# Another order of VectorE's work in the last three tiles of a routed feed-forward kernel

## The chip, the cores and the metric

One core of a Trainium2 chip runs the whole kernel: TensorE (PE), VectorE (DVE), ScalarE (ACT), GpSimd (POOL) and the DMA queues, the main ones of which SyncE (SP) and POOL start. The metric is the device time of one execution in microseconds; the number shown for a kernel is the median of its runs. The profiled execution has a span (first to last instruction of the trace) and a time of its own, which is a little longer.

## The reference

`x` has 4 sequences of 512 tokens of width 256. The first layer is an attention by correlation (16 lags, chosen by FFT). The second layer, the one that the change touches, is a feed-forward network with 4 experts of which each token takes 2:

```python
x = x + xattn(layernorm(x), ctx, ctx)
xf = layernorm(x).reshape(-1, 256)
topk_vals, topk_idx = top_k(xf @ wr + br, 2)
gates = softmax(topk_vals)
h = gelu(einsum('nd,edh->enh', xf, w1) + b1)        # w1: 4 x 256 x 1024
y = einsum('enh,ehd->end', h, w2) + b2              # w2: 4 x 1024 x 256
c = gelu(b1) @ w2 + b2                              # per expert
out = x + sum over the 2 experts of gate * (y_sel - c_sel + c.sum(experts))
```

All is float32.

## The kernel before

The token rows are first scattered into one region per expert (`rows_by_expert`). After that the kernel walks over tiles of rows of one expert: 16 whole tiles of 256 rows (tiles 0 to 15, `ND` = 16) and then 3 half tiles of 128 rows (tiles 16, 17 and 18, `NT` = 19). A table in SBUF (`tile_table`) says which expert a tile has; an engine that needs it loads it into a register first (the TENSOR_LOAD rows of an engine's order).

Every float32 product is made from a rounded high part and a low part, which is why the names end in `hi` and `lo`. For a tile `t` the steps are:

- SP loads the rows, PE transposes them (L1357), ACT makes the high part of x (`split_x`, L600), DVE the low part (`split_x`, L969 for a half tile). ACT makes the high part of the expert's w1 (`split_w1`, L591, two copies) and DVE its low part `w1lo` (`split_w1`, L1004, two subtractions).
- `up(t)` on PE (L1378 and L1379 for half tiles, 32 matmuls): x times w1, in four PSUM banks of two hidden chunks each. In a half tile the high and low parts of x stand side by side in one 256-wide operand, so that each bank holds two partial results per chunk, which DVE adds (`add_halves`, a TENSOR_REDUCE on L982, four of them). ACT applies the GELU (L623, two for each bank) and rounds the result (`hidden_hi`, L610); DVE subtracts (`split_h`, `hidden_lo`, L991, four of them).
- `down(t)` on PE (L1399 to L1401, 24 matmuls for a half tile): the hidden parts times w2. PE's order is written out: `up(t)`, then `down(t-1)`, then `up(t+1)`; after the last `up(18)` come `down(17)` and `down(18)`.
- DVE adds a row (`shift_y`, `y_shifted`, L1013). POOL multiplies by the gate (`y_gated`, L455), makes a one-column step that carries its waits (`wait_step`, L463) and starts an indirect DMA that adds the rows to the output (L464). `take_in` and `pass_meta` on DVE are small copies of the rows' token numbers and gates (L1022, L1031, L1032).

Each engine runs its own list in order; semaphores order the engines among each other. The waits that matter here:

```python
# PE, up(t):       pe.wait_ge(s_xlo, t + 1); pe.wait_ge(s_w1lo, 2 * t + 2)
#   t > 16, bank q:  pe.wait_ge(s_sum, KF * (t - 1 - ND) + h // 2 + 1)   # sums of the half tile before
# PE, down(t), bank q: pe.wait_ge(s_hlo, KF * t + h // 2 + 1)
# ACT, split_w1(t): s_h, s_w1lo of t - 2, s_gelu of t - 1; it stands behind the GELUs of tile t - 1
# ACT, gelus(t), bank q: s_sum of that bank, s_hlo of the tile before
# DVE, pass_meta(t): s_add, all of the output additions of tile t - 2
# POOL, add_rows(t): before its first DMA, s_add of all of tile t - 1
```

In the kernel before, DVE's `tile(t)` for a half tile does: `take_in` and `split_x` of tile t+1, `add_halves(t)`, `split_h(t)`, `split_w1(t+1)`, `shift_y(t-1)`, `pass_meta(t)`. The last one has no next tile and does `shift_y(17)` before `split_h(18)`.

Of the kernel before, what the change touches and what calls it, by code (L numbers as in the profile page):

```python
# [20 lines left out]
HC = H // P  # L21
# [3 lines left out]
NS = TS // P  # L25
# [3 lines left out]
ND = 2 * N // TS  # L29
NT = ND + E - 1  # L30
# [27 lines left out]
def xattn_ffn_kernel(nc, x, ctx_in, wq, wk, wv, wo, w1, b1, w2, b2, wr, br, consts, out):  # L58
    with ExitStack() as stack:
# [10 lines left out]
        def sem(name):  # L70
            return stack.enter_context(nc.semaphore(name))
# [15 lines left out]
        def chunks(t):  # L87

            return NS * ND + t - ND if isinstance(t, int) and t > ND else NS * t

        def slots(t):

            return range(1 if isinstance(t, int) and t >= ND else NS)

        def y_bank(t, s):

            return YB + ((t - ND) % NS if isinstance(t, int) and t >= ND else s)
# [117 lines left out]
        def log_bank(b):  # L215
# [34 lines left out]
        s_b1c, s_h, s_gelu, s_hhi, s_hlo, s_f2 = [sem(n) for n in  # L250
            ("b1_tile_ready", "hidden_sums", "gelu_ready", "hidden_hi_ready", "hidden_lo_ready", "expert_out")]
# [13 lines left out]
        KF = HC // 2  # L265

        def in_pairs(eng, tile, first, last):

            pairs = (last + 1 - first) // 2
            with eng.Fori(0, pairs) as j:  # L270
                for k in range(2):
                    t0 = first + k
                    tile(2 * j + t0, t0 % 2, j + t0 // 2)
            if (last + 1 - first) % 2:
                tile(last, last % 2, last // 2)
# [442 lines left out]
        def _(dve):  # L718
# [247 lines left out]
            def split_x(t, r):  # L966
                dve.wait_ge(s_xhi, t + 1)
                if len(slots(t)) < NS:
                    v.tensor_tensor(xhi[:, r, :, P:TS], ps[:, XT, :].rearrange("p (c n) -> p c n", c=DC)[:, :, 0:P],  # L969
                                    xhi[:, r, :, 0:P].bitcast(F32), ALU.subtract).then_inc(s_xlo, 1)  # L970
                    return
                v.tensor_tensor(xlo[:, r, :, :].rearrange("p c n -> p (c n)"), ps[:, XT, :],
                                xhi[:, r, :, :].rearrange("p c n -> p (c n)").bitcast(F32), ALU.subtract).then_inc(s_xlo, 1)

            def add_halves(t):

                dve.wait_ge(s_gelu, HC * t)
                dve.wait_ge(s_hlo, KF * t)
                for q in range(KF):
                    dve.wait_ge(s_h, HC * t + 2 * q + 2)  # L980
                    both = ps[:, HB + q, :].rearrange("p (h a n) -> p h n a", h=2, a=2)
                    v.tensor_reduce(hs[:, 2 * q:2 * q + 2, P:TS], both, X, ALU.add).then_inc(s_sum, 1)  # L982

            def split_h(t, r, early=False, qs=range(KF)):
                n = len(slots(t)) * P
                if not early:
                    dve.wait_ge(s_f2, chunks(t - 1))
                for q in qs:
                    two = slice(2 * q, 2 * q + 2)
                    dve.wait_ge(s_hhi, KF * t + q + 1)  # L990
                    v.tensor_tensor(hlo[:, r, two, 0:n], hs[:, two, 0:n], hhi[:, r, two, 0:n].bitcast(F32),  # L991
                                    ALU.subtract).then_inc(s_hlo, 1)

            def split_w1(t, r):

                if isinstance(t, int) and t == 0:
                    dve.wait_ge(s_table, 1)
                    dve.wait_ge(s_cross, 2 * B)
                if isinstance(t, int) and t == 1:
                    dve.wait_ge(s_dfull, use_of["front", B - 1, 3] + 1)  # L1000
                e = dve.value_load(table[0:1, 0, bass.ds(t, 1)], min_val=0, max_val=E - 1)
                dve.wait_ge(s_w1hi, 2 * t + 2)
                for c in range(DC):
                    v.tensor_tensor(w1lo[:, r, c, :], w1raw[:, bass.ds(e, 1), c, :].rearrange("p a h -> p (a h)"),  # L1004
                                    w1hi[:, r, c, :].bitcast(F32), ALU.subtract).then_inc(s_w1lo, 1)

            def shift_y(t, first=False):
                e = dve.value_load(table[0:1, 0, bass.ds(t, 1)], min_val=0, max_val=E - 1)
                for s in slots(t):
                    dve.wait_ge(s_f2, chunks(t) + s + 1)  # L1010
                    if not first:
                        dve.wait_ge(s_yg, chunks(t - 1) + s + 1)
                    v.tensor_tensor(yk[:, s, :], ps[:, y_bank(t, s), 0:D], kb[:, bass.ds(e, 1), :].rearrange("p a d -> p (a d)"),  # L1013
                                    ALU.add).then_inc(s_yk, 1)

            def take_in(t, r, turn, first=False):

                dve.wait_ge(s_xg[r], 16 * (turn + 1))
                if not first:
                    dve.wait_ge(s_meta, 2 * t - 2)  # L1020
                n = len(slots(t))
                v.tensor_copy(meta[:, r, 0:n, :], xg[:, r, 0:n, D:ROW]).then_inc(s_taken, 1)  # L1022

            def pass_meta(t, r, first=False):

                e = dve.value_load(table[0:1, 0, bass.ds(t, 1)], min_val=0, max_val=E - 1)
                dve.wait_ge(s_taken, t + 1)
                if not first:
                    dve.wait_ge(s_add, 16 * chunks(t - 1))
                n = len(slots(t))  # L1030
                v.tensor_copy(idt[:, r, 0:n, :], meta[:, r, 0:n, 0:1].bitcast(I32)).then_inc(s_meta, 1)  # L1031
                v.tensor_copy(gt[:, r, 0:n, :], meta[:, r, 0:n, bass.ds(e + 1, 1)]).then_inc(s_meta, 1)  # L1032

            def tile(t, r, turn, edge=None):
                if edge != "last":
                    take_in(t + 1, 1 - r, turn + r)
                    split_x(t + 1, 1 - r)
                if len(slots(t)) < NS:
                    add_halves(t)
                if edge == "last":  # L1040
                    shift_y(t - 1)
                split_h(t, r)
                if edge != "last":
                    split_w1(t + 1, 1 - r)
                    shift_y(t - 1)
                pass_meta(t, r)

            flat = "p e d -> p (e d)"

# [26 lines left out]
            for i in range(NI):  # L1076
                last = v.tensor_scalar(xn[:, 0, i, :], xn[:, 0, i, :], mv[:, i, 0:1], rstd[:, i, :], ALU.subtract, ALU.mult)
# [76 lines left out]
            pass_meta(3, 1)  # L1154
            dve.wait_ge(s_table, 2)
            tile(4, 0, 2)
            in_pairs(dve, tile, 5, ND - 2)
            for t in range(ND - 1, NT):
                tile(t, t % 2, t // 2, "last" if t == NT - 1 else None)
            shift_y(NT - 1)  # L1160


        @block.tensor
# [336 lines left out]
```

## Time and profile before

| what | value |
|---|---|
| median of 3 runs | 369.79 us (369.58 to 369.82) |
| the profiled execution, its own time | 369.89 us |
| its span | 367.9 us |
| PE busy in it | 344.8 us, 94% of the span |
| DVE busy | 252.2 us, 69% |
| ACT busy | 217.7 us, 59% |
| POOL busy | 167.1 us, 45% |

A busy share is a mean over all stages. The three half tiles fill the last 44 us of the span, from 324.4 us on, and the row of PE's granted clock falls below its highest tenth nowhere else than in the last four of the forty slices. Times in the rows are us from the span's start.

### The profile page before, as it was taken

How to read it: one execution, taken by the hardware profiler on the slowest of the kernel's cores; microseconds unless marked ns; L12 is line 12 of the kernel's file. 1: busy time of each engine (PE TensorE's matmuls, PEld its weight loads, DVE VectorE, ACT ScalarE, POOL GpSimd, SP SyncE). 2: the span in 40 equal slices, each digit the busy share in tenths (PEclk: the TensorE clock that was granted, in tenths of full speed). 3: DMA queues.
4: the chain of work that ended last, by engine and by line, in shares of the span. 5: the costliest groups of instructions: out<-in, count | busy, mean ns of one | idle time of the engine just before them, and what ended most of it. 6: DMA issues, size and time to landing. Idle time of an engine off the chain costs nothing.

```text
span 367.9 us, 8183 instructions
## 1 busy us (share of the span) xinstructions
PE 344.8 (94%) x2463; PEld 321.1 (87%) x2464; DVE 252.2 (69%) x657; ACT 217.7 (59%) x438; POOL 167.1 (45%) x216
## 2 busy tenths in 40 slices
PE   8899999999989999999989999999999999999660
PEld 7788688778779689999979999999999999999660
DVE  4565698779799878989965666656665665478530
ACT  1432666555426459999397667866686667856220
POOL 3490611746817147187555532454235523454331
PEclk9999999999999999999999999999999999999896
DMA  8962354345423553162353213331233113312200
GB/s 272 385 212 96 115 200 145 117 143 184 133 86 134 141 175 118 52 183 75 41 107 59 46 17 54 58 54 19 38 52 58 29 14 41 45 19 27 26 2 0
DMA packets 25819, 34.69 MB, mean 94 GB/s; under 512 B 2976, under 2 KB 22336, under 8 KB 25792
## 3 DMA queue, kind: packets, MB, share of 16 engines
q0 software_dynamic: 7664, 12.67, 17.0%
q1 hardware_dynamic: 13776, 17.48, 15.0%
q10 hardware_dynamic: 4352, 4.20, 4.0%
q8 instruction: 14, 0.23, 0.3%
q14 instruction: 13, 0.11, 0.1%
HBM read 22.17 MB, written 12.56 MB: 94 GB/s over the span
## 4 chain that ended last, share of the span: by engine, by line
PE 68%; DVE 10%; issue 6%; DMA 5%; POOL 4%; ACT 4%; DVEq 1%; SPq 1%; ACTq 0%; POOLq 0%
PE banks L1209 8%; PE banks L1399 7%; PE banks L1400 7%; PE banks L1401 7%; PE banks L1381 7%; PE banks L1382 7%; PE banks L1383 7%; PE banks L1184 3%; PE banks L1232 3%; PE banks L1378 2%; PE banks L1379 2%; ACT hidden L623 2%; PE banks L1357 2%; DVE w1lo L1004 1%; POOL rows_by_expert L418 1%
## 5 line engine op out<-in xcount | busy, mean ns | idle before, releaser
L1399 PE MATMUL banks<-w2hi,hidden_hi 128*128 x280 | 78.8, 282 | 1.5 <-DVE hidden_lo L991 1.2
L1400 PE MATMUL banks<-w2lo,hidden_hi 128*128 x280 | 79.1, 283 | 0.0
L1401 PE MATMUL banks<-w2hi,hidden_lo 128*128 x280 | 79.1, 282 | 0.0
L1381 PE MATMUL banks<-xhat_hi,w1hi 128*128 128x256 f32 x256 | 73.8, 288 | 1.5 <-DVE w1lo L1004 0.8
L991 DVE TENSOR_TENSOR hidden_lo<-hidden,hidden_hi 128x512 fp32r<-128x512 f32 (+1 forms) x76 | 48.3, 653 | 39.1 <-ACT hidden_hi L610 38.9
L1382 PE MATMUL banks<-xhat_lo,w1hi 128*128 128x256 f32 x256 | 72.4, 283 | 0.0
L1383 PE MATMUL banks<-xhat_hi,w1lo 128*128 128x256 f32 x256 | 72.4, 283 | 0.0
L455 POOL TENSOR_TENSOR y_gated<-y_shifted,gates_tile 128x256 f32<-128x256 f32 x35 | 32.4, 925 | 85.3 <-DVE y_shifted L1013 79.6
L464 POOL DMA_INDIRECT out<-y_gated,tokens_tile x35 | 56.6, 1616 | 16.3 <-issue 16.3
L623 ACT ACTIVATE hidden<-banks,b_tile 128x256 f32<-128x256 f32 x128 | 53.3, 467 | 17.2 <-PE banks L1383 10.5
L1399 PEld LDWEIGHTS banks<-w2hi,hidden_hi 128*128 128x128 f32 x280 | 53.2, 190 | 1.9 <-issue 1.9
L1401 PEld LDWEIGHTS banks<-w2hi,hidden_lo 128*128 128x128 f32 x280 | 52.6, 188 | 0.0
L1400 PEld LDWEIGHTS banks<-w2lo,hidden_hi 128*128 128x128 f32 x280 | 52.4, 187 | 0.0
L1381 PEld LDWEIGHTS banks<-xhat_hi,w1hi 128*128 128x128 f32 x256 | 49.0, 191 | 2.2 <-issue 1.0
L1382 PEld LDWEIGHTS banks<-xhat_lo,w1hi 128*128 128x128 f32 x256 | 49.1, 192 | 0.0
L1383 PEld LDWEIGHTS banks<-xhat_hi,w1lo 128*128 128x128 f32 x256 | 49.0, 191 | 0.0
L1004 DVE TENSOR_TENSOR w1lo<-w1raw,w1hi 128x1024 fp32r<-128x1024 f32 x38 | 45.3, 1233 | 4.6 <-issue 3.5
L610 ACT ACTIVATE hidden_hi<-hidden 128x512 fp32r<-128x512 f32 (+1 forms) x76 | 45.5, 598 | 3.6
L418 POOL DMA_INDIRECT rows_by_expert<-rows_ring,positions x32 | 34.9, 1089 | 22.1 <-DVE rows_ring L877 12.3
L591 ACT ACTIVATE w1hi<-w1raw 128x1024 fp32r x38 | 38.2, 1052 | 7.5 <-issue 5.4
L600 ACT ACTIVATE xhat_hi<-banks 128x512 fp32r<-128x512 f32 (+1 forms) x19 | 10.7, 561 | 28.7 <-PE banks L1357 28.7
L499 ACT ACTIVATE spectra<-banks 128x512 f32<-128x512 f32 x16 | 9.6, 598 | 22.7 <-PE banks L1184 22.7
(218 smaller groups left out, 650.1 us busy)
## 6 DMA issues: line engine op xcount, KB each, us to landing
rows_in<-rows_by_expert SPq DMA_DIRECT2D x16, 261.0 KB, 3.6
w1raw<-in_L_ffn_w POOLq DMA_DIRECT2D x4, 1024.0 KB, 6.2
w_stage<-in_L_ffn_w ACTq DMA_DIRECT2D x16, 256.0 KB, 2.8
x_ring<-in_x SPq DMA_DIRECT2D x4, 512.0 KB, 5.6
ctx_ring<-in_ctx SPq DMA_DIRECT2D x4, 512.0 KB, 4.7
residual_ring<-in_x SPq DMA_DIRECT2D x4, 512.0 KB, 7.3
out<-residual_ring SPq DMA_DIRECT2D x4, 512.0 KB, 2.6
rows_by_expert<-blank_row SPq DMA_DIRECT2D x6, 261.0 KB, 4.5
```

The lines of the kernel that those rows point to most:

```text
L418: pool.indirect_dma_start(out=rows[:, :], out_offset=bass.IndirectOffsetOnAxis(ap=pos[:, b, k, i:i + 1], axis=0), in_=pay[:, r, i, :], in_ ...
L464: pool.indirect_dma_start(out=out_rows, out_offset=bass.IndirectOffsetOnAxis(ap=idt[:, r, s, :], axis=0), in_=yg[:, r, s, :], in_offset=No ...
L610: nc_act(hhi[:, r, two, 0:n], hs[:, two, 0:n], ACT.Copy).then_inc(s_hhi, 1)
L623: nc_act(dst, src, ACT.Gelu, bias=b1c[:, r, h:h + 1]).then_inc(s_gelu, 1)
L991: v.tensor_tensor(hlo[:, r, two, 0:n], hs[:, two, 0:n], hhi[:, r, two, 0:n].bitcast(F32), ALU.subtract).then_inc(s_hlo, 1)
L1004: v.tensor_tensor(w1lo[:, r, c, :], w1raw[:, bass.ds(e, 1), c, :].rearrange("p a h -> p (a h)"), w1hi[:, r, c, :].bitcast(F32), ALU.subtra ...
L1381: mm(dst, w1hi[:, r, c, w], xhi[:, r, c, :], start=(c == 0), stop=False)
L1382: mm(dst, w1hi[:, r, c, w], xlo[:, r, c, :], start=False, stop=False)
L1383: last = mm(dst, w1lo[:, r, c, w], xhi[:, r, c, :], start=False, stop=(c == DC - 1))
L1399: mm(dst, hh, whi, start=(h == 0), stop=False)
L1400: mm(dst, hh, wlo, start=False, stop=False)
L1401: last = mm(dst, hl, whi, start=False, stop=(h == HC - 1))
```

## The change

DVE's work for the three half tiles is taken out of `tile` and written out in `half_tiles`. No instruction of compute is added or removed; the order on DVE alone changes, and the wait of `add_halves`, for all of the tile before at once, becomes one for each bank. For half tile 16 and 17 the low part of the next w1 now stands ahead of the additions. In tile 17 the low parts of its hidden values alternate bank by bank with the additions of tile 18; in tile 18 `shift_y(17)` moves behind the first of four low parts, and the token copies `pass_meta` of tiles 17 and 18 stand behind that alternation and behind the last low part.

```diff
-            def add_halves(t):
-                dve.wait_ge(s_gelu, HC * t)
-                dve.wait_ge(s_hlo, KF * t)
-                for q in range(KF):
+            def add_halves(t, qs=range(KF)):
+                for q in qs:
+                    if t == ND:
+                        dve.wait_ge(s_hlo, KF * (t - 1) + q + 1)
+                    dve.wait_ge(s_gelu, HC * (t - 1) + 2 * q + 2)
                     dve.wait_ge(s_h, HC * t + 2 * q + 2)
                     both = ps[:, HB + q, :].rearrange("p (h a n) -> p h n a", h=2, a=2)
                     v.tensor_reduce(hs[:, 2 * q:2 * q + 2, P:TS], both, X, ALU.add).then_inc(s_sum, 1)
...
+            def half_tiles():
+                first, second, third = range(ND, NT)
+                take_in(second, second % 2, second // 2)
+                split_x(second, second % 2)
+                split_w1(second, second % 2)
+                add_halves(first)
+                split_h(first, first % 2)
+                shift_y(first - 1)
+                pass_meta(first, first % 2)
+                take_in(third, third % 2, third // 2)
+                split_x(third, third % 2)
+                split_w1(third, third % 2)
+                add_halves(second)
+                shift_y(first)
+                for q in range(KF):
+                    split_h(second, second % 2, False, (q,))
+                    add_halves(third, (q,))
+                pass_meta(second, second % 2)
+                split_h(third, third % 2, False, range(0, 1))
+                shift_y(second)
+                split_h(third, third % 2, False, range(1, KF))
+                pass_meta(third, third % 2)
+                shift_y(third)
```

The first place is DVE's list in half tile 17, from the low part of x of tile 18 on (`w1lo` here is that of tile 18, `hidden` the sums of tile 17, `hidden_lo` its low parts). Before:

```order
L969 TENSOR_TENSOR xhat_hi<-banks,xhat_hi 128x2x128 [waits xhat_hi_ready]
L982 TENSOR_REDUCE hidden<-banks 128x2x128 [waits hidden_sums,hidden_lo_ready,gelu_ready]
L982 TENSOR_REDUCE hidden<-banks 128x2x128 [waits hidden_sums] x3
L991 TENSOR_TENSOR hidden_lo<-hidden,hidden_hi 128x2x128 [waits hidden_hi_ready,expert_out]
L991 TENSOR_TENSOR hidden_lo<-hidden,hidden_hi 128x2x128 [waits hidden_hi_ready] x3
L1001 TENSOR_LOAD tile_table
...
L1004 ISA [waits w1_hi_ready]
L1004 TENSOR_TENSOR w1lo<-w1raw,w1hi 128x1024
...
L1013 TENSOR_TENSOR y_shifted<-banks,row_shift 128x256
```

And now, with the line numbers of the changed file:

```order
L969 TENSOR_TENSOR xhat_hi<-banks,xhat_hi 128x2x128 [waits xhat_hi_ready]
L1002 TENSOR_LOAD tile_table
...
L1005 ISA [waits w1_hi_ready]
L1005 TENSOR_TENSOR w1lo<-w1raw,w1hi 128x1024
...
L983 TENSOR_REDUCE hidden<-banks 128x2x128 [waits hidden_sums,gelu_ready] x4
...
L1014 ISA [waits y_gated_ready,expert_out]
L1014 TENSOR_TENSOR y_shifted<-banks,row_shift 128x256
L992 TENSOR_TENSOR hidden_lo<-hidden,hidden_hi 128x2x128 [waits hidden_hi_ready,expert_out]
L983 TENSOR_REDUCE hidden<-banks 128x2x128 [waits hidden_sums,gelu_ready]
L992 TENSOR_TENSOR hidden_lo<-hidden,hidden_hi 128x2x128 [waits hidden_hi_ready,expert_out]
```

The two subtractions for w1 moved ahead of the four additions and the four low parts; the addition of the row moved ahead of the low parts; and the low parts now take turns with the additions of tile 18. The same move of `w1lo` ahead of additions is made in half tile 16.

The second place is the end of DVE's list, after the last addition of tile 18. Before, `pass_meta(17)` stood ahead of these rows' four additions:

```order
L1013 ISA [waits y_gated_ready,expert_out]
L1013 TENSOR_TENSOR y_shifted<-banks,row_shift 128x256
L991 TENSOR_TENSOR hidden_lo<-hidden,hidden_hi 128x2x128 [waits hidden_hi_ready,expert_out]
L991 TENSOR_TENSOR hidden_lo<-hidden,hidden_hi 128x2x128 [waits hidden_hi_ready] x3
...
L1031 COPY tokens_tile<-rows_meta 128x1 [waits added,meta_taken]
...
L1032 COPY gates_tile<-rows_meta 128x1
```

Now:

```order
L1032 COPY tokens_tile<-rows_meta 128x1 [waits added,meta_taken]
...
L1033 COPY gates_tile<-rows_meta 128x1
L992 TENSOR_TENSOR hidden_lo<-hidden,hidden_hi 128x2x128 [waits hidden_hi_ready,expert_out]
...
L1014 ISA [waits y_gated_ready,expert_out]
L1014 TENSOR_TENSOR y_shifted<-banks,row_shift 128x256
L992 TENSOR_TENSOR hidden_lo<-hidden,hidden_hi 128x2x128 [waits hidden_hi_ready,expert_out]
L992 TENSOR_TENSOR hidden_lo<-hidden,hidden_hi 128x2x128 [waits hidden_hi_ready] x2
```

The first low part of tile 18 no longer stands behind the row addition that waits for `down(17)`, but behind the token copies of tile 17, which wait for output additions.

## Rows read from the trace of the kernel before

**Rows 1.** The page, part 4: the chain that ended last, share by engine.

```profile
PE 68%; DVE 10%; issue 6%; DMA 5%; POOL 4%; ACT 4%; DVEq 1%; SPq 1%; ACTq 0%; POOLq 0%
```

**Rows 2.** Timeline of PE: start, us, engine, line, operation [idle before].

```profile
341.00 0.28 PE L1401 MATMUL banks<-w2hi,hidden_lo 128*128 x1
344.15 0.55 PE L1378 MATMUL banks<-xhat_hi,w1hi 128*128 128x256 f32 x1 [2.86 <-issue]
...
349.33 0.28 PE L1399 MATMUL banks<-w2hi,hidden_hi 128*128 x1
...
352.08 0.28 PE L1401 MATMUL banks<-w2hi,hidden_lo 128*128 x1
353.61 0.38 PE L1399 MATMUL banks<-w2hi,hidden_hi 128*128 x1 [1.24 <-DVE hidden_lo L991]
```

**Rows 3.** Windows, PE alone: stretch, us, busy (instructions), granted clock, DMA.

```profile
334.35:338.25 3.90, 3.90 (x33) 1.00 0.00 0
344.15:347.05 2.90, 2.90 (x13) 0.50 0.00 0
353.60:356.80 3.20, 3.13 (x24) 1.00 0.00 0
```

**Rows 4.** Timeline of DVE, half tiles 16 to 18.

```profile
325.66 0.42 DVE L969 TENSOR_TENSOR xhat_hi<-banks,xhat_hi 128x256 fp32r<-128x256 f32 x1
326.00 1.29 DVE L982 TENSOR_REDUCE hidden<-banks 128x256 f32<-128x512 f32 x2
...
331.89 2.36 DVE L1004 TENSOR_TENSOR w1lo<-w1raw,w1hi 128x1024 fp32r<-128x1024 f32 x2 [0.33 <-issue]
334.17 0.75 DVE L1013 TENSOR_TENSOR y_shifted<-banks,row_shift 128x256 f32<-128x256 f32 x2
...
341.69 2.36 DVE L1004 TENSOR_TENSOR w1lo<-w1raw,w1hi 128x1024 fp32r<-128x1024 f32 x2 [0.33 <-issue]
...
352.51 0.42 DVE L1013 TENSOR_TENSOR y_shifted<-banks,row_shift 128x256 f32<-128x256 f32 x1 [2.29 <-PE banks L1401]
352.86 1.86 DVE L991 TENSOR_TENSOR hidden_lo<-hidden,hidden_hi 128x256 fp32r<-128x256 f32 x4
...
356.88 0.42 DVE L1013 TENSOR_TENSOR y_shifted<-banks,row_shift 128x256 f32<-128x256 f32 x1 [2.04 <-PE banks L1401]
```

**Rows 5.** Timeline of ACT: w1 of tiles 17 and 18, GELUs of tile 16.

```profile
320.37 2.01 ACT L591 ACTIVATE w1hi<-w1raw 128x1024 fp32r x2
...
326.79 0.69 ACT L623 ACTIVATE hidden<-hidden,b_tile 128x128 f32<-128x128 f32 x2 [1.72 <-DVE hidden L982]
...
331.52 2.01 ACT L591 ACTIVATE w1hi<-w1raw 128x1024 fp32r x2 [0.42 <-issue]
```

**Rows 6.** Timeline of DVE and POOL where both worked on SBUF, earlier tiles.

```profile
162.08 2.76 DVE L1004 TENSOR_TENSOR w1lo<-w1raw,w1hi 128x1024 fp32r<-128x1024 f32 x2
163.02 2.27 POOL L455 TENSOR_TENSOR y_gated<-y_shifted,gates_tile 128x256 f32<-128x256 f32 x1
...
196.19 1.73 POOL L455 TENSOR_TENSOR y_gated<-y_shifted,gates_tile 128x256 f32<-128x256 f32 x1
196.77 0.69 DVE L991 TENSOR_TENSOR hidden_lo<-hidden,hidden_hi 128x512 fp32r<-128x512 f32 x1 [1.50 <-ACT hidden_hi L610]
```

**Rows 7.** Timeline of POOL: second halves of tiles 14 and 15, the end.

```profile
326.69 1.21 POOL L455 TENSOR_TENSOR y_gated<-y_shifted,gates_tile 128x256 f32<-128x256 f32 x1
...
337.22 1.21 POOL L455 TENSOR_TENSOR y_gated<-y_shifted,gates_tile 128x256 f32<-128x256 f32 x1
...
354.57 1.60 POOL L464 DMA_INDIRECT out<-y_gated,tokens_tile  x1 [0.47 <-issue]
...
358.24 0.19 POOL L463 TENSOR_TENSOR wait_step<-wait_step 128x1 f32<-128x1 f32 x1 [0.17 <-POOL y_gated L455]
```

**Rows 8.** DMA issues: output additions issued 354 to 356, us to landing.

```profile
out<-y_gated,tokens_tile POOLq DMA_INDIRECT x1, 2.7
```

**Rows 9.** POOL's output additions from 300 us on, eleven of them, time to landing.

```profile
DMA to landing us min/median/max: 2.7/3.8/4.5
```

More of the change, by code:

```diff
@@ L1032, in pass_meta, with tile @@
                 v.tensor_copy(gt[:, r, 0:n, :], meta[:, r, 0:n, bass.ds(e + 1, 1)]).then_inc(s_meta, 1)
[L1034 to L1041, printed above, removed]
+            def tile(t, r, turn):
+                take_in(t + 1, 1 - r, turn + r)
+                split_x(t + 1, 1 - r)
                 split_h(t, r)
-                if edge != "last":
-                    split_w1(t + 1, 1 - r)
-                    shift_y(t - 1)
+                split_w1(t + 1, 1 - r)
+                shift_y(t - 1)
                 pass_meta(t, r)
+            def half_tiles():
[21 more added lines that the diff above has]
+                shift_y(third)
             flat = "p e d -> p (e d)"
@@ L1157, in _ @@
             in_pairs(dve, tile, 5, ND - 2)
-            for t in range(ND - 1, NT):
-                tile(t, t % 2, t // 2, "last" if t == NT - 1 else None)
-            shift_y(NT - 1)
+            tile(ND - 1, (ND - 1) % 2, (ND - 1) // 2)
+            half_tiles()
         @block.tensor
```

## Prediction

> **What bounds the kernel now.** I read the page first, for what ends last: TensorE has 68% of that chain [rows 1], so only a moment in which PE stands still, or runs slower, can be won. Next the timeline of PE over the three half tiles, for those moments. The reader is to see two [rows 2]. The last matmul of `down(16)` starts at 341.00 us, and `up(18)` starts at 344.15; matmuls follow each other by 0.12 us (23 steps from 349.33 to 352.08 make 2.75), so PE could have gone on at 341.12 and lost 3.03 us. The second lies between 352.08 and 353.61, ahead of `down(18)`: 1.41 us more than a step. Then the windows, for the clock [rows 3]: full in `up(17)`, which took 3.90 us, 0.50 (the 1.2 GHz level) in the first 2.90 us of `up(18)` after the first gap, full again after the second. `up(18)` took 349.33 - 344.15 = 5.18 us, 1.28 more than `up(17)` for the same 32 matmuls.
>
> Last the timelines of DVE, ACT and POOL, for who is late. DVE's low part of w1 for tile 18 begins at 341.69 and lasts 2.36, to 344.05 [rows 4]; PE starts 0.10 later. Its high part was there since 333.53 (331.52 + 2.01) [rows 5]: `w1lo` only stood behind the additions and low parts of tile 17. Ahead of `down(18)`, `shift_y(17)` waited for `down(17)` and started at 352.51, the low parts behind it at 352.86 [rows 4], and PE 0.75 after that.
>
> **The change part by part.** Nothing is added or removed, so I follow DVE's new list with durations of the old one.
>
> *Half tile 16.* The part of x ends at 326.08 (325.66 + 0.42). `w1lo(17)` comes next; ACT had finished its source at 322.38 (320.37 + 2.01), so nothing is waited for but the register load, 0.33 as in the idle time before the old `w1lo` [rows 4, 5]: start 326.41. Behind it the next instruction starts after 2.28 (331.89 to 334.17). Here the new place has a neighbour: POOL's multiplication of tile 14's second half, 326.69 to 327.90 [rows 7]. In the one earlier row where `w1lo` met such a multiplication, the pair took 2.76 instead of 2.36, and POOL 2.27 instead of 1.21; where a low part of the hidden values met one, it kept its 0.69 and only POOL grew, to 1.73 [rows 6, 7]. So the price for DVE lies between 0 and 0.40; I take 0.40, since it is the same instruction. The four additions start at 329.09 then, the first ends at 329.78 (0.69 each, 0.60 apart: two took 1.29). Before, they began at 326.00 and the GELUs at 326.79, 0.10 behind the first one's end; they now begin at 329.88, 3.09 later. All four banks' GELUs and roundings ended 0.42 before 331.52, at 331.10 [rows 5], so now at 334.19.
>
> That lateness is hidden from PE twice: `up(17)` waits for these sums, the last ends at 331.6, and it starts at 334.21 at the earliest; `down(16)` needs the first low part of tile 16 at 338.1, and the last is there at 334.65 (the low parts end 0.46 behind the rounding: 331.89 - 0.33 - 331.10). Without that cover each us would cost one. `w1lo(17)` itself ended 0.10 before `up(17)` started (331.89 + 2.36 = 334.25 against 334.35); now it is early, and PE goes as fast from the transposes into `up(17)` as into `up(16)`. I put this at 0.14.
>
> *From tile 16 to `up(18)`.* This is where the lateness shows up next. ACT takes w1 of tile 18 behind the GELUs of tile 16: 334.19 + 0.42 = 334.61. The two copies take 2.01 [rows 5]; a small copy of the bias and the high part of x follow, which I put at 0.55 together by DVE's 0.42 for the same shape: 337.2. In that time DVE does the last low part of tile 16, `shift_y(15)` and the token copies, to about 336. So DVE's part of x runs from 337.25 to 337.67, `w1lo(18)` starts at 338.00. POOL's multiplication of tile 15's second half started 3.05 behind `shift_y(15)` (337.22 - 334.17) [rows 4, 7]; `shift_y(15)` now starts at 334.98, so it comes at 338.03, right into `w1lo(18)`. With 0.40 again, the additions of tile 17 start at 340.68 and the first ends at 341.37. `up(18)` needs that sum and `w1lo(18)`: 341.47 with the 0.10. PE is there at 341.12 - 0.14 = 340.98. So of the 3.03 us 0.49 is left. A gap so short is followed by the full clock, as the longer second gap of the kernel before was [rows 2, 3], so `up(18)` takes 3.90: to 345.37.
>
> The Trainium skill (SBUF — State Buffer, § SBUF: two separate sides) says that VectorE with two SBUF inputs and a GpSimd operation that reads SBUF share a lock which the first to start keeps for a whole instruction while the other fully blocks. By that rule alone the `w1lo` that starts first would pay nothing and the sum would be 0.49 lower; the row at 162.08 shows both longer and the one at 196.77 POOL alone, so the trace agrees in part. This paragraph enters no number of the sum.
>
> *Tile 17 and 18 on DVE.* The four additions leave DVE free at 343.08; `shift_y(16)` (`down(16)` is done at 341) takes 0.35 to the next start, as at 352.51. Then four pairs: an addition starts 0.34 behind a subtraction from the same shape (325.66 to 326.00), the next low part 0.60 behind that, 0.94 a pair. Low parts start at 343.43, 344.37, 345.31 and 346.25; PE can use each 0.75 later, at 347.00 for the last; `down(17)` wants them at 345.37, 346.09, 346.81 and 347.53. No wait. The last addition starts at 346.59, the two token copies follow at 347.2. Their wait, for tile 15's output additions, is the new thing ahead of the first low part of tile 18: POOL's second DMA of tile 15 goes out about 2 us behind the start of its multiplication, or 3 if that is stretched as at 163.02, and lands at most 4.5 later [rows 9], by 345.6: over. The first low part of tile 18 starts at 347.35 and PE can use it at 348.10, `down(17)` ending at 345.37 + 2.87 = 348.24. The 1.41 is gone, but not whole: `shift_y(17)` still waits for `down(17)` (0.43 after its last matmul's start at 348.12, as from 352.08 to 352.51) and starts at 348.55, so the second low part starts at 348.90 and PE has it at 349.65. Its first bank ended at 348.96; 0.69 is lost. From there 18 matmuls to the end: before, 353.61 to the last `shift_y` at 356.88 was 3.27 with 24 of them, so 3.27 - 0.72 = 2.55: `shift_y(18)` at 352.20 instead of 356.88 [rows 2, 4].
>
> *The tail.* POOL's step for tile 18 runs 1.36 behind that (358.24 - 356.88), at 353.56, and waits for the addition of tile 17. Its DMA goes out 2.06 behind `shift_y(17)` (354.57 - 352.51), at 350.61, and lands 2.7 later [rows 8], at 353.3. In time, by 0.25.
>
> **Sum**, against the profiled execution's own 369.89 us (0.10 over the median): -0.14 into `up(17)`; -3.03 + 0.49 at `up(18)`; -1.28 of half clock; -1.41 + 0.69 at `down(18)`: together -4.68, which the two times of the last `shift_y` give too. 369.89 - 4.68 = 365.21; from the median, 365.1.
>
> **The rivals.** (a) *POOL takes nothing from `w1lo`.* The row at 162.08 speaks against that, the one at 196.77 for it [rows 6]. The chain to `up(18)` is then 0.80 shorter, its 0.49 gone: 364.6. (b) *The wait only moves.* `up(18)` now hangs on a chain of nine steps through ACT and DVE, from the sums of tile 16 to the first sum of tile 17; each 0.1 more in a step is paid whole. One to 1.5 us in all would make 366.1 to 366.6, and from a wait as long as the old 2.86 on, the half clock comes back with 1.28. Against it: every step has a row. (c) *The addition of tile 17 lands late*, after the median of 3.8 us [rows 9] instead of 2.7: 1.1 less the cover of 0.25 is 0.85, 366.0. Against it, the tile's own row [rows 8]. (d) *No change*: PE waits at 344.15 for something other than `w1lo`, since the row names no releaser (`issue`). Then `up(18)` stays where it is, and only `down(18)`'s 0.72 could come, 369.1 to 369.8. The 0.10 between the end of `w1lo` and PE's start, seen at both tile 17 and tile 18, speaks against it. (e) *Slower*: the sums of tile 16, 3.09 us later, hold ACT so long that `w1lo(18)` comes later than in the kernel before. It decides when the chain's 341.47 is 4.1 us late, 345.6: the gain of 4.68 - 1.28 (the clock falls again) - 4.1 is then below -0.7, 370.5. Nothing in the rows makes 4 us more of a chain that takes 12 in all, from 329.09 on.
>
> **How the numbers follow.** The sum as it stands 0.55, (a) 0.22, (b) 0.09, (c) 0.06, (d) 0.04, (e) 0.04. Something under 0.2%, 0.7 us, couldn't be told from no change here. Faster: 0.92, same 0.04, slower 0.04. I predict 365.1 us. The range goes from 364.2, a little under (a), for half of the 0.69 that may also be hidden, to 366.2, which takes in (c) and the shorter half of (b).
>
> **What would show it.** Right: no gap over 1 us in PE after 324 us and a full clock to the last matmul; `w1lo(17)` near 326.4, the GELUs of tile 16 about 3 us later, `w1lo(18)` near 338 and one of the two longer than 2.4 us; the start of `up(18)` tied to the first sum of tile 17; a gap of about 0.7 after the first bank of `down(18)`. Wrong: a PE gap before `up(18)` over 1 us, or at a new place (`up(17)`, `down(16)`), token copies that wait for additions, or a last `wait_step` that starts more than 1.4 us after the last `shift_y`.

## The result and the profile after

The changed kernel takes 365.16 us (median of 4 runs, 364.77 to 365.66) against 369.75 us: ratio 0.9877, 95% interval 0.986 to 0.9894. It is faster by 4.6 us, or 1.2%.

The page's chain of work now has more of PE and less of what PE waited for (before: [rows 1]):

```profile
PE 76%; DMA 6%; DVE 5%; POOL 4%; issue 4%; ACT 1%; SPq 1%; DVEq 0%; ACTq 0%; POOLq 0%
```

The profiled execution has a span of 363.6 us. In it the half tiles begin later than in the kernel before: `up(16)` starts at 324.87 instead of 324.41, since PE waited longer in the routing part, which the change doesn't touch (above all at 133 us, 1.32 us instead of 0.67 for the ranks of the rows). So I compare times from the start of `up(16)`; to the end of the span it is 43.49 us before and 38.73 after, 4.76 less, and 38.76 in a second profile of the changed kernel.

PE's timeline after (start, us, engine, line, operation, idle before), which answers to [rows 2]:

```profile
341.34 0.28 PE L1422 MATMUL banks<-w2hi,hidden_lo 128*128 x1
341.95 0.36 PE L1399 MATMUL banks<-xhat_hi,w1hi 128*128 128x256 f32 x1 [0.32 <-DVE hidden L983]
...
349.94 0.38 PE L1420 MATMUL banks<-w2hi,hidden_hi 128*128 x1 [0.33 <-DVE hidden_lo L992]
```

Two gaps are left: 0.61 us from start to start before `up(18)`, where 3.15 were, and 0.61 inside `down(18)`, where 1.53 were ahead of it; a step takes 0.12. The first is now released by the sums of tile 17 and no longer by w1. The windows of `up(17)`, `up(18)` and the rest of `down(18)` have the full clock (stretch, us, busy, granted clock; [rows 3] before):

```profile
334.67:338.59 3.92, 3.92 (x35) 1.00 0.00 0
341.95:345.86 3.91, 3.91 (x33) 1.00 0.30 34
349.94:352.50 2.56, 2.45 (x18) 1.00 0.00 0
```

DVE after, which answers to [rows 4]:

```profile
326.85 2.86 DVE L1005 TENSOR_TENSOR w1lo<-w1raw,w1hi 128x1024 fp32r<-128x1024 f32 x2 [0.30 <-issue]
329.63 2.47 DVE L983 TENSOR_REDUCE hidden<-banks 128x256 f32<-128x512 f32 x4
...
338.20 3.00 DVE L1005 TENSOR_TENSOR w1lo<-w1raw,w1hi 128x1024 fp32r<-128x1024 f32 x2 [0.33 <-issue]
341.13 2.47 DVE L983 TENSOR_REDUCE hidden<-banks 128x256 f32<-128x512 f32 x4
...
349.04 0.42 DVE L1014 TENSOR_TENSOR y_shifted<-banks,row_shift 128x256 f32<-128x256 f32 x1 [0.93 <-PE banks L1422]
349.38 1.52 DVE L992 TENSOR_TENSOR hidden_lo<-hidden,hidden_hi 128x256 fp32r<-128x256 f32 x3
...
352.53 0.42 DVE L1014 TENSOR_TENSOR y_shifted<-banks,row_shift 128x256 f32<-128x256 f32 x1 [1.08 <-PE banks L1422]
```

ACT after, with the GELUs of tile 16, w1 and x of tile 18, which answers to [rows 5]:

```profile
330.43 0.69 ACT L623 ACTIVATE hidden<-hidden,b_tile 128x128 f32<-128x128 f32 x2 [4.89 <-DVE hidden L983]
...
335.04 2.01 ACT L591 ACTIVATE w1hi<-w1raw 128x1024 fp32r x2 [0.30 <-issue]
336.95 0.19 ACT L593 ACTIVATE b_tile<-b1t 128x8 f32 x1
337.05 0.36 ACT L600 ACTIVATE xhat_hi<-banks 128x256 fp32r<-128x256 f32 x1
```

The GELUs start 5.56 us after `up(16)`, where it was 2.38 before (326.79 - 324.41): 3.2 later, as the price of `w1lo(17)` ahead of the sums. Both `w1lo` pairs grew, from 2.36 to 2.86 and 3.00 us. POOL, in the same stretches, shows what they met (the multiplication took 1.21 and the wait step 0.19 before, [rows 7]):

```profile
327.15 1.48 POOL L455 TENSOR_TENSOR y_gated<-y_shifted,gates_tile 128x256 f32<-128x256 f32 x1
328.77 0.99 POOL L463 TENSOR_TENSOR wait_step<-wait_step 128x1 f32<-128x1 f32 x1
...
338.65 1.47 POOL L455 TENSOR_TENSOR y_gated<-y_shifted,gates_tile 128x256 f32<-128x256 f32 x1
340.26 0.99 POOL L463 TENSOR_TENSOR wait_step<-wait_step 128x1 f32<-128x1 f32 x1
...
353.96 0.19 POOL L463 TENSOR_TENSOR wait_step<-wait_step 128x1 f32<-128x1 f32 x1 [0.25 <-DMA out<-y_gated,tokens_tile]
```

The wait step of tile 14 ends at 329.76, 0.05 after `w1lo` (326.85 + 2.86). The last row is the end of the kernel: tile 18's step waited for the output addition of tile 17, 0.25 us where it stood idle for 0.17 before [rows 7].

### The profile page after: what moved, and what is told of

Read it like the earlier page. It is cut to its first block, busy times and chain, and to the rows that moved or that the text cites. A ratio compares the mean times of both kernels' runs of the same rounds, so it can differ in the third digit from the quotient of the medians.

```text
span 363.6 us, 8196 instructions
## 1 busy us (share of the span) xinstructions
PE 343.1 (94%) x2463; PEld 319.5 (88%) x2464; DVE 252.2 (69%) x657; ACT 217.3 (60%) x438; POOL 169.0 (46%) x216
## 4 chain that ended last, share of the span: by engine, by line
PE 76%; DMA 6%; DVE 5%; POOL 4%; issue 4%; ACT 1%; SPq 1%; DVEq 0%; ACTq 0%; POOLq 0%
PE banks L1421 8%; PE banks L1402 8%; PE banks L1420 8%; PE banks L1422 8%; PE banks L1403 8%; PE banks L1404 8%; PE banks L1230 8%; PE banks L1205 3%; PE banks L1253 3%; PE banks L1378 2%; PE banks L1399 2%; PE banks L1400 2%; DMA row_shift<-in_L_ffn_b 2%; POOL rows_by_expert L418 1%; DMA ctx_ring<-in_ctx 1%
## 5 line engine op out<-in xcount | busy, mean ns | idle before, releaser
L464 POOL DMA_INDIRECT out<-y_gated,tokens_tile x35 | 57.4, 1641 | 15.7 <-issue 15.7
```

What stands on the lines that cost most here:

```text
L464: pool.indirect_dma_start(out=out_rows, out_offset=bass.IndirectOffsetOnAxis(ap=idt[:, r, s, :], axis=0), in_=yg[:, r, s, :], in_offset=No ...
```

## The experiments

Times of whole runs scatter here by a microsecond or more: in the profiles `up(16)` starts anywhere from 323.76 to 325.23 us, because of waits in the routing part. So beside each median I give the time from the start of `up(16)` to the end of the span in that kernel's profile, called the *half-tile time*: 43.49 before, 38.73 and 38.76 changed. The span is given in tenths, so these times are good to 0.05.

**w1 of tile 18 alone.** In the order of the kernel before, one instruction pair is moved. (The waits of `add_halves` for each bank are those of the changed kernel, here and in the kernels that follow.) The cut is written as an edit of that order.

```diff
 take_in(third), split_x(third)
+split_w1(third, third % 2)
 add_halves(second)
 split_h(second, second % 2)
-split_w1(third, third % 2)
 shift_y(first)
```

> The kernel before, with one move alone: the low part of w1 for tile 18 ahead of tile 17's additions; all else in the old order. My theory, that this one instruction was what PE stood still for: up(18) starts without a wait and at the full clock, so 3.03 + 1.28 us are gained; the row addition of tile 17 still stands ahead of tile 18's low parts and costs most of the old 1.41 us; 365.7 us, between 365.3 and 366.2. The rival, that the gain comes from additions and low parts taking turns and from the waits per bank: the place of w1 matters little, 369 us or more.

Measured: 366.09 us, ratio 0.9897 (0.9875 to 0.992), half-tile time 39.57. `up(18)` follows `down(16)` by one step of 0.12 at the full clock, with no idle time, and the 1.5 us ahead of `down(18)` stay. PE in this kernel, and its window:

```profile
341.83 0.29 PE L1419 MATMUL banks<-w2hi,hidden_lo 128*128 x1
341.95 0.29 PE L1396 MATMUL banks<-xhat_hi,w1hi 128*128 128x256 f32 x1
...
348.55 0.28 PE L1419 MATMUL banks<-w2hi,hidden_lo 128*128 x1
350.05 0.38 PE L1417 MATMUL banks<-w2hi,hidden_hi 128*128 x1 [1.22 <-DVE hidden_lo L992]
```

```profile
341.95:345.75 3.80, 3.80 (x34) 1.00 0.31 35
```

So this one pair brings 3.92 of the 4.76 us; the rival's 369 is out. (The last `shift_y` comes 4.2 us earlier; some 0.3 of it goes in the tail, where the last step waits for the addition of tile 17.)

**Old places of w1, new end.** The complement, again as an edit of the order of the kernel before; w1 of tile 17 too stays behind the low parts of tile 16.

```diff
 split_h(second, second % 2)
 split_w1(third, third % 2)
 shift_y(first)
+add_halves(third)
 pass_meta(second, second % 2)
-add_halves(third)
+split_h(third, third % 2, False, range(0, 1))
 shift_y(second)
-split_h(third, third % 2)
+split_h(third, third % 2, False, range(1, KF))
```

> The complement: the low parts of w1 stay behind the hidden low parts of tile 16 and 17 as before, only the end is new (token copies of tile 17 behind the additions of tile 18, first low part of tile 18 ahead of the row addition of tile 17). My theory: the 3 us gap and the half clock stay, ahead of down(18) some 0.9 us is gained and the wait for the output addition of tile 17 takes 0.1 of it back: 369.0 us (368.7 to 369.3). The rival (order of the end and taking turns carry the gain): under 367.5.

Measured: 369.05 us, ratio 0.9976 (0.9959 to 0.9992). The median is what my theory said, and the end alone brings less than 1 us. The gap of PE ahead of `up(18)` is as long as before, though this kernel too has the waits for each bank, so it is not they that close it. Its profile however was one of the quickest of its 12 runs (367.92; the others 367.79 to 369.81), and in it the half-tile time is 41.37: `up(18)` behind the gap ran at the full clock. Timeline and window of PE in this kernel:

```profile
344.27 0.36 PE L1397 MATMUL banks<-xhat_hi,w1hi 128*128 128x256 f32 x1 [2.85 <-issue]
```

```profile
344.27:347.17 2.90, 2.90 (x24) 1.00 0.00 0
```

In the kernel before, an idle time of 2.86 us was followed by a clock of 0.50 [rows 2, 3]. So the half clock is not what such a gap costs every time. To see how often, I profiled the kernel before twice more.

> The kernel before as it is, for the clock after its gap of 3 us. The kernel w1_in_old_places had the same gap and kept the full clock in its profile. If the fall is a matter of how the gap lies, some profiles of the kernel before show it and some do not: 43.5 us from the start of up(16) to the end with it, 42.2 without. If the fall follows every gap of that length in this kernel: 43.5 again.

> The same once more: 43.5 us from the start of up(16) to the end with the half clock, 42.2 without.

Measured: 369.87 and 369.63 us, half-tile time 43.64 both times, with a low clock behind the gap in both; the first one's window:

```profile
344.00:346.90 2.90, 2.90 (x15) 0.57 0.00 0
```

So the half clock came in all three profiles of the kernel before and not in that of its near twin. It began 0.5 us before PE's restart in the first, and 0.4 and 1.3 us after it in the others. That it is a matter of the execution and not of the kernel is likely from the times: of the 22 runs of the kernel before that were timed beside the later experiments, on two chips, four took 368.55 to 368.65 us with a mean granted clock of 0.991, and all others 369.51 or more with 0.987 or less (in the 17 timed beside the first experiments the groups run into each other); of the 12 runs of `w1_in_old_places`, two took 367.79 and 367.92 with 0.992 and 0.991, one of them the profiled one, and all others 368.59 or more with 0.987 or less. The quicker runs of the kernel before have no trace, so this is not shown, nor is what decides it.

**Half tile 16 in its old order.**

```diff
 split_x(second, second % 2)
-split_w1(second, second % 2)
 add_halves(first)
 split_h(first, first % 2)
+split_w1(second, second % 2)
 shift_y(first - 1)
```

> The changed kernel with half tile 16 in its old order (additions and low parts first, then w1 of tile 17). My theory: the 0.5 us that PE still waits at up(18) come from the sums of tile 16, which stand behind w1 of tile 17 and hold up ACT and with it w1 of tile 18; with the old order the first sum of tile 17 is 1.5 us early, the wait is gone, and up(17) starts 0.14 later: 0.35 under the changed kernel, 364.8 us by its median of 365.16. The rival, that w1 of tile 17 had to go first too: up(17) or a later stage waits and the time is that of the changed kernel or more, 365.2 to 366.

Measured: 364.62 us (364.27 to 364.86), ratio 0.9857 (0.9833 to 0.9882), half-tile time 38.31, which is 0.42 to 0.45 less than the changed kernel's. `w1lo(18)` on DVE and the start of `up(18)` on PE in this kernel:

```profile
336.07 2.80 DVE L1005 TENSOR_TENSOR w1lo<-w1raw,w1hi 128x1024 fp32r<-128x1024 f32 x2 [0.31 <-issue]
```

```profile
340.89 0.29 PE L1422 MATMUL banks<-w2hi,hidden_lo 128*128 x1
341.01 0.29 PE L1399 MATMUL banks<-xhat_hi,w1hi 128*128 128x256 f32 x1
```

`w1lo(18)` starts 11.78 us after `up(16)` instead of 13.33, and the wait ahead of `up(18)` is gone. So the part of the change in tile 16 costs, by holding up the GELUs and ACT's copy of the next w1. Of the kernels that compute the whole result it has the lowest median; its interval overlaps that of the changed kernel, and it is the profiles that show the 0.4.

**POOL's multiplication cut down.**

```diff
+wide = 1 if isinstance(t, int) and t in (ND - 2, ND - 1) and s == 1 else D
-nc.gpsimd.tensor_tensor(yg[:, r, s, :], yk[:, s, :], gt[:, r, s, :].broadcast_to((P, D)), ...
+nc.gpsimd.tensor_tensor(yg[:, r, s, 0:wide], yk[:, s, 0:wide], gt[:, r, s, :].broadcast_to((P, wide)), ...
...
```

> The changed kernel, in which POOL multiplies only the first of 256 columns for the second half of tiles 14 and 15 (the others keep an older tile's values, so part of the gate multiplication is left out); POOL's tiles 13 to 15 are written out instead of looped. My theory, that this multiplication makes the pairs of w1 subtractions longer (2.86 and 3.00 us instead of 2.36): both pairs take 2.4 to 2.5, the wait ahead of up(18) is gone, about 0.5 us gained: 364.7 us. The rival, that POOL's DMA preparation or its wait step does it: the pairs stay at 2.7 or more and the time at 365.2.

Measured: 364.49 us, ratio 0.9854 (0.983 to 0.9878), half-tile time 38.19, 0.54 to 0.57 less than the changed kernel's. Both pairs on DVE are back at 2.36:

```profile
326.39 2.36 DVE L1006 TENSOR_TENSOR w1lo<-w1raw,w1hi 128x1024 fp32r<-128x1024 f32 x2 [0.31 <-issue]
...
337.23 2.36 DVE L1006 TENSOR_TENSOR w1lo<-w1raw,w1hi 128x1024 fp32r<-128x1024 f32 x2 [0.32 <-issue]
```

while POOL's DMA preparation and its wait step still stood beside them:

```profile
325.73 1.59 POOL L465 DMA_INDIRECT out<-y_gated,tokens_tile  x1 [0.47 <-issue]
...
327.80 1.00 POOL L464 TENSOR_TENSOR wait_step<-wait_step 128x1 f32<-128x1 f32 x1
```

So it is the wide multiplication that lengthens VectorE's pair; the one-column step beside it takes 1.00 us instead of 0.19 and costs VectorE nothing. The Trainium skill (SBUF — State Buffer, § SBUF: two separate sides) says that when VectorE has two SBUF inputs and a GpSimd operation reads SBUF, the first to start holds the shared ports for its whole instruction while the other fully blocks. The steps of 0.99 and 1.00 us agree; that VectorE's pair pays 0.44 to 0.64 and POOL some 0.3 in the same meeting shows that both can lose within one pair. Taken singly, the two subtractions of a pair lasted 1.31 and 1.63 us in the first meeting in the changed kernel and 1.45 and 1.63 in the second, where each takes 1.22 undisturbed: most of the loss falls on the one that started while the multiplication ran, and a part on the one that had started before it, which by that rule would lose nothing.

**The row addition ahead of all low parts again.**

```diff
-split_h(third, third % 2, False, range(0, 1))
 shift_y(second)
-split_h(third, third % 2, False, range(1, KF))
+split_h(third, third % 2)
```

> The changed kernel with the row addition of tile 17 ahead of all low parts of tile 18 again, as before the change. My theory: down(18) can start only 0.75 us after the first low part, which waits for down(17) again: PE's gap there goes from 0.5 to 1.4 us, 0.8 to 0.9 us slower than the changed kernel, 366.0 us. The rival, that this order is worth nothing since the end hangs on the output addition of tile 17, which goes out at the same time: 365.2.

Measured: 366.03 us, ratio 0.9909 (0.9887 to 0.9932), against 364.94 for the changed kernel on the same chip; half-tile time 39.54. PE's gap ahead of `down(18)` is 1.43 again:

```profile
347.50 0.28 PE L1421 MATMUL banks<-w2hi,hidden_lo 128*128 x1
348.93 0.38 PE L1419 MATMUL banks<-w2hi,hidden_hi 128*128 x1 [1.15 <-DVE hidden_lo L992]
```

So this part of the change is worth 0.8 us by the half-tile times, as expected; the intervals of the medians overlap.

**Two low parts ahead of the row addition.** In the changed kernel (`two_low_parts`), and with half tile 16 in its old order as well (`both`):

```diff
-split_h(third, third % 2, False, range(0, 1))
+split_h(third, third % 2, False, range(0, 2))
 shift_y(second)
-split_h(third, third % 2, False, range(1, KF))
+split_h(third, third % 2, False, range(2, KF))
```

> The changed kernel with two low parts of tile 18 instead of one ahead of the row addition of tile 17. PE's gap of 0.5 us in down(18) goes. My theory of the tail: POOL's step for tile 18 then waits for the output addition of tile 17, which goes out no earlier, so that only some 0.1 us of the 0.5 arrives: 365.1 us (365.0 to 365.3). The rival, that the end follows PE: 364.7.

> Half tile 16 in its old order and two low parts of tile 18 ahead of the row addition of tile 17. By my theory of the tail the end follows the end of down(17), not of down(18): as tile 16's old order alone, 364.7 to 364.8 us. By the rival that the end follows PE, both gains add: 364.3 us.

> The changed kernel as it is, beside the others on the same chip. Its four runs so far lie in two groups, 364.8 and 365.6 us. If these are two outcomes of the kernel's earlier part, both should be seen again: a median between 364.8 and 365.6.

Measured: 366.07 us for the two low parts (ratio 0.9896, 0.9873 to 0.9918), 365.41 for both (0.989, 0.9866 to 0.9915), 364.94 for the changed kernel again (0.9881, 0.9858 to 0.9905; 364.52 to 365.9). Half-tile times 39.86, 39.04 and 38.76. PE's gap in `down(18)` is gone in both kernels and `shift_y(18)` starts 27.29 us after `up(16)` instead of 27.66, but the end comes 1.1 us later. I had the direction wrong. POOL in `two_low_parts`:

```profile
351.15 1.59 POOL L464 DMA_INDIRECT out<-y_gated,tokens_tile  x1 [0.34 <-issue]
352.61 0.79 POOL L455 TENSOR_TENSOR y_gated<-y_shifted,gates_tile 128x256 f32<-128x256 f32 x1
354.88 0.19 POOL L463 TENSOR_TENSOR wait_step<-wait_step 128x1 f32<-128x1 f32 x1 [1.49 <-DMA out<-y_gated,tokens_tile]
```

and the landing of that addition, in us at the row's end:

```profile
out<-y_gated,tokens_tile POOLq DMA_INDIRECT x1, 3.6
```

It lands after 3.6 us instead of the 2.7 of [rows 8], and the last tile's step waits 1.49 for it. The end does hang on the addition of tile 17, as I had said, but that addition is not always equally quick. Since POOL's multiplication of tile 18 had moved into the 1.59 us of issue, I took it away, to ACT:

```diff
...
+act.wait_ge(s_yk, chunks(last) + 1)
+nc_act(yg[:, last % 2, 0, :], yk[:, 0, :], ACT.Copy, scale=gt[:, last % 2, 0, :]).then_inc(s_yg, 1)
```

> The kernel of two_low_parts, in which ACT instead of POOL multiplies the last tile by its gates. In two_low_parts the output addition of tile 17 landed 3.6 us after its issue instead of 2.7, and POOL's multiplication of tile 18 ran inside its 1.6 us of issue. New theory, that this overlap holds the addition back: without it the landing takes 2.7 to 2.9 and the time from the start of up(16) to the end of the span falls from 39.86 to 38.7 to 38.9 us. The rival, that the landing got longer for another reason (the low part of tile 18 next to POOL's wait step, or chance): 3.4 us or more and 39.4 to 39.9.

> The kernel of both (half tile 16 in the old order, two low parts ahead of the row addition), with ACT multiplying the last tile by its gates. If the end hangs on the output addition of tile 17 and that lands 2.7 us after its issue: from the start of up(16) to the end 38.3 us, as with the old order of tile 16 alone (38.31), although PE ends 0.6 earlier. If the end followed PE: 37.8.

Measured: 366.13 us (ratio 0.9907, 0.9886 to 0.9928) and 365.6 (0.9886, 0.9867 to 0.9906), half-tile times 39.62 and 38.90. POOL in `act_gates_last`:

```profile
350.79 1.59 POOL L465 DMA_INDIRECT out<-y_gated,tokens_tile  x1 [0.34 <-issue]
354.42 0.18 POOL L464 TENSOR_TENSOR wait_step<-wait_step 128x1 f32<-128x1 f32 x1 [2.05 <-DMA out<-y_gated,tokens_tile]
```

Still 3.63 us from issue to step, with nothing of POOL's between. The theory of the overlapping multiplication has fallen. What goes together in the traces is the last `shift_y` on DVE: in the four kernels with a slow landing (3.2 to 3.6 us; the two with two low parts and the two with ACT, of which `act_gates_last` has only the 3.63 to the step on record) it starts 0.81 to 0.88 us after the issue of tile 17's addition, within its 1.59 us; where it starts 1.24 us after it or later (the changed kernel's second profile, w1 of tile 18 alone, the old order of tile 16, the kernel before), the landing takes 2.7. DVE in `two_low_parts`, and POOL and DVE in the second profile of the changed kernel:

```profile
352.03 0.42 DVE L1014 TENSOR_TENSOR y_shifted<-banks,row_shift 128x256 f32<-128x256 f32 x1 [0.70 <-PE banks L1422]
```

```profile
350.27 1.59 POOL L464 DMA_INDIRECT out<-y_gated,tokens_tile  x1 [0.47 <-issue]
351.76 0.42 DVE L1014 TENSOR_TENSOR y_shifted<-banks,row_shift 128x256 f32<-128x256 f32 x1 [1.14 <-PE banks L1422]
```

The same holds for all additions from 324 us on whose landing is on record, 63 in nine traces: with some work of DVE between 0.6 and 1.2 us after the issue they took 3.2 to 4.2 us (48 of them), without it 2.7 to 2.8 (15). But at 185 and 195 us there are additions without DVE's work in that time which took 3.8 to 4.8, so it can't be the whole of it. That is a coincidence of times and no experiment separated it; the cause of the longer landing stays open.

## Why the prediction was right

It said 365.1 us and 365.16 was measured; the steps hold too, by the half-tile times, with some sizes off. That the medians meet within 0.1 us is partly luck: the four runs lie at 364.8 and at 365.5 to 365.7, and the half-tile time fell by 4.76 where the sum had 4.68.

- **Into `up(17)`**, -0.14: `up(17)` starts 9.80 us after `up(16)` instead of 9.94. As said.
- **At `up(18)`**, -3.03 + 0.49: the distance from the last matmul of `down(16)` fell from 3.15 to 0.61, 2.54 less, which is the sum's figure. Within it two sizes were off and cancelled: the two `w1lo` pairs paid 0.50 and 0.64 instead of 0.40 each, and ACT's way to the part of x took less: 2.37 us (335.04 to 337.41) with 0.30 ahead of it, where the sum had 2.6 with 0.42. `w1_of_18_only` shows that the move of this pair is what closes the gap, `tile_16_old_order` that the 0.49 comes from tile 16's lateness, and `pool_narrow` that POOL's multiplication is enough of it to close the wait as well. The paragraph on the lock took the pair for one instruction; the half of it that lost most was the second.
- **The half clock**, -1.28: `up(18)` takes 3.79 us from first to last start instead of 5.06. Right here; but the term is not due to the gap in each execution, as `w1_in_old_places` showed, and in the two later profiles of the kernel before it was 1.5. So "from a wait as long as the old 2.86 on", in rival (b), is too sharp.
- **At `down(18)`**, -1.41 + 0.69: the distance fell from 1.53 to 0.61, so 0.92 less and not 0.72. The term mis-sized is the 0.75 us that I took from a low part's start to PE; with PE waiting in the middle of `down(18)` it was 0.56 (349.38 to 349.94). Ahead of `down(18)` it was 0.66 in the two later profiles of the kernel before, so the 0.75 of the one profile was itself high. `row_ahead_again` shows the order's worth apart: 0.8.
- **The tail**: "in time, by 0.25" did not hold; the cover was gone. The step came 2.86 us after the issue of tile 17's addition, where the sum had the landing at 2.7 and nothing from there to the step, and `shift_y(18)` came 0.13 sooner than in the sum. The last step's idle time is 0.25 us instead of 0.17, and 0.07 of the 4.81 that `shift_y(18)` gained do not arrive. By that, one sign of being wrong was there: the last `wait_step` started 1.43 us after the last `shift_y`, over the 1.4 named (1.37 in the second profile). It cost 0.07 us here, and 1.5 and 1.3 in `two_low_parts` and `both`.

Of the rivals, that PE waited for something other than `w1lo` is refuted by `w1_of_18_only` together with `w1_in_old_places`; that the wait only moves holds for the 0.49 counted; that the addition lands late did not happen in the changed kernel but did in four others; that POOL takes nothing from `w1lo` is refuted by the pairs of 2.86 and 3.00 us here beside the 2.36 in `pool_narrow`; that tile 16's lateness makes the kernel slower is refuted by `w1lo(18)`, which started 13.33 us after `up(16)` and 17.28 before.

## What to carry to other kernels

When an engine that feeds TensorE keeps its list in order, ask of each instruction at its head which ready instruction behind it TensorE will stand still for, and move that one up; but count who else then starts later: the same move one tile earlier, where TensorE had lost only 0.14 us, cost 0.4 us through ScalarE. Before closing the last gap of the main engine, look for the chain that ends the kernel: here it was an output addition issued earlier, and 0.4 us won on TensorE came out as a loss of 1.1, for a reason that stays open. Where whole runs scatter by more than the effect, measure in the profiles from an event that the change cannot touch.

## What was not expected of the hardware

- An idle time of TensorE of 2.85 us was followed by the full clock in the one profile of one kernel, and one of 2.84 to 2.86 by a loss of 1.3 to 1.5 us at the lower level in each of three profiles of another. The clock fell 0.5 us before the restart, or 0.4 or 1.3 after it.
- A one-column GpSimd operation takes 0.19 us alone and 0.99 to 1.00 beside VectorE's subtractions of two SBUF operands, ending 0.05 after them; a 256-column one made a pair of those longer by 0.44 to 0.64 us.
- The same indirect output addition landed 2.7 us after its issue in some kernels and 3.2 to 3.6 in others that differ in the order or the engine of the work around it, with its 1.59 us on GpSimd unchanged; the cause is not shown.
